# Nine-stage hybrid block: the first heads' score stacks built on TensorE in the three softmax stages

## Chip, cores and metric

One Trainium2 chip, eight cores. The program runs on all eight at once; core c works on batch element c mod 4, so each of the four sequences is handled by two cores. They do the same work up to the last softmax attention, in which each takes half of the queries. The metric is the device time of one execution in microseconds, that of the slowest core. A core has five engines with instruction lists of their own: TensorE (PE in the profile; PEld is its weight load), VectorE (DVE), ScalarE (ACT), GpSimd (POOL) and SyncE (SP, which here only issues DMAs). Semaphores order them.

## The reference

Eight residual blocks on x of shape (4, 512, 128), each on a layernorm of its input. The change is in the three with softmax:

```python
# L0_attn_a: 16 heads of 8 channels, q and k normalised per head
q, k, v = split(x @ w_qkv)                     # (B, H, S, 8) each
q, k = _layernorm(q, q_gamma, q_beta), _layernorm(k, k_gamma, k_beta)
out = softmax(q @ k.T / sqrt(8)) @ v           # no mask
# L0_attn_b: through 32 latent channels, causal
Q, K, V = (x @ W_dq) @ W_uq, (x @ W_dkv) @ W_uk, (x @ W_dkv) @ W_uv
# L1_attn_b: plain causal attention, 16 heads of 8 channels
Q, K, V = einsum('bsm,qhkm->qbhsk', x, w_qkv)
# L0_ffn (runs twice): 6 layers of windowed local attention + GELU feed-forward
x = attn_layer(shift_tokens(x), Wqkv[i], q_scale[i], k_scale[i], Wo[i]) + x
x = ffn_layer(shift_tokens(x), ln_g[i], ln_b[i], W1[i], b1[i], W2[i], b2[i]) + x
```

The order is L0_attn_a, L0_ffn, L0_attn_b, L0_ffn again, L1_attn_a (linear attention), L1_ffn, L1_attn_b, L1_ffn.

## The kernel before

One program runs nine stages one after the other: loading and transposing x; `small_attention` of kind "norm" (L0_attn_a); `local_block` (six layers); `small_attention` of kind "latent" (L0_attn_b); `local_block`; `linear_attention`; `swiglu`; `split_attention` (L1_attn_b); `swiglu`. Every stage is a generator for each engine; a step number k, counted from `FIRST` (about -33) up, sets the order in which an engine's instructions stand. Step k = 0 holds the scores of head 0.

**A softmax stage.** The projected queries and keys (channels on partitions, positions along the row) are cut into three bf16 pieces by ACT, with DVE forming the rest in between (`cut_pieces`). A head's scores are one bf16 matmul over a stack of 72 rows, which pairs the three pieces of eight query channels (`qs`) with those of the keys (`ks`). To make the stacks, SP stores the three pieces in HBM (`store_cut`; semaphore `cut_stored`) and then loads them back in the order of the stacks (`stack_keys`, `stack_queries`, in slices of heads, `STACK_HEADS`). Head h's scores run at step h; DVE takes each row's maximum (L1592, in the split stage L2047). Every four heads PE transposes the maxima, ACT copies them (`mf`), POOL cuts them, SP loads them as three more rows of `qs`. `LAG` steps later (9; 11 in the split stage) the turned scores, with the maximum subtracted in the matmul, go to ACT's exponential and then to the product with the values. So the first turned score stands behind all the scores of heads 0 to 9.

**The norm stage does more.** It forms for each of the six local layers the product `wvo[l]` of Wv and Wo, which both local blocks use: PE turns Wv (TURN, eight transposes, L1376), ACT and DVE keep it, PE multiplies (LOWER and UPPER, 16 matmuls each, L1395), ACT stores 1 MB (L1416). `PRODUCT_STEPS` places the 18 parts: layers 0 to 2 before the first score, layers 3 to 5 at k = 3 to 8. SP loads the weights (`load_weights`, 512 KB of Wqkv and 512 KB of Wo for a layer): four layers at `FIRST`, two between the slices of stacks. The first turned score (k = 9) is in PE's order behind UPPER of layer 5.

Also in the norm stage: the entry's layernorm is done along partitions, by a centring matmul, ACT's Square, a variance matmul, ACT's Ln and Exp and a DVE product into `hb` (L1616). At `FIRST` ACT issues eight small DMAs, the four gammas and betas (`gb`) and `layer_rows`, the feed-forward's small vectors of all layers, which PE transposes into bank `FFC` (L1269) for the local blocks. POOL sets the stacks' constant rows (`ks`, `qs`, `va`).

**The split stage** makes its queries, keys and values one after the other through one bank, and picks this core's half of the queries with the mask `mine` (`choose`).

Of the kernel before, what the change touches and what calls it, by code (L numbers as in the profile page):

```python
# [13 lines left out]
P = 128  # L14
# [18 lines left out]
NORM_SCALE = 2.0 ** 16  # L33

# [70 lines left out]
class Core:  # L105


    def __init__(self, nc, ctx, d):
# [7 lines left out]
        self.ident16 = sb(ctx, "ident16", [P, P], BF16)  # L116
        self.mean_w = sb(ctx, "mean_w", [P, P])
# [79 lines left out]
def load_and_transpose(core):  # L197
# [4 lines left out]
    xt = core.region(*LOCAL_AHEAD)("xt", [P, TB, P])  # L202
# [15 lines left out]
    def tensor(pe):  # L218
        pe.wait_ge(loaded_id.sem, 16)
        pe.wait_ge(loaded.sem, 16)  # L220
        for t in range(TB):
            last = pe.transpose(core.ps[:, 0, t * P:t * P + P], xt[:, t, :], core.ident[:, :])
        last.then_inc(turned.sem, 1)

        pe.wait_ge(moved.sem, 1)
        pe.wait_ge(centring_loaded.sem, 16)
        pe.wait_ge(made.sem, CONSTS)
        yield
# [5 lines left out]
    def vector(dve):  # L234
        dve.memset(core.z[64:P, 0:1], 0.0)
        dve.memset(core.za[64:P, 0:1], 0.0)
        dve.wait_ge(loaded_id.sem, 16)
        dve.tensor_copy(core.ident16[:, :], core.ident[:, :])
        dve.wait_ge(turned.sem, 1)
        dve.tensor_copy(core.x[:, :], core.ps[:, 0, :]).then_inc(moved.sem, 1)  # L240
        yield

    turned.leave(1)
# [738 lines left out]
STORE_STEPS = (2, 3, 4, 8, 9, 10)  # L982
STACK_HEADS = (slice(0, 2), slice(2, 6), slice(6, 11), slice(11, 16))
EARLY_PRODUCTS = 3
LOADED_EARLY = 4
PRODUCT_STEPS = [-20, -18, -17, -16, -14, -14, -13, -12, -11, 3, 4, 4, 5, 6, 6, 7, 8, 8]


def small_attention(core, kind, local=None, source=None):
# [20 lines left out]
    else:  # L1010
# [3 lines left out]
    ACT_STACKS = 2 if kind == "norm" else len(STACK_HEADS)  # L1014
# [16 lines left out]
    ld_stack = ev("sa_ld_low", "sa_ld_high", "sa_ld_third", "sa_ld_fourth")  # L1031
    ld_small = ev("sa_ld_small")
    wv_turned, turned_act, turned_dve, vw_made, made_act, made_dve = ev(
        "wv_turned", "wv_turned_act", "wv_turned_dve", "vw_made", "vw_made_act", "vw_made_dve")
    ld_vw = ev(*(f"vw_ld_{l}" for l in range(DEPTH)))
    ffc_kept = ev("ffc_kept")
# [32 lines left out]
    def evictions_at(k):  # L1069

        return products_at(k) if k > -15 else [part for early in range(FIRST, -14) for part in products_at(early)] if k == -15 else []

    def made_late(l, what):

        return EARLY_PRODUCTS + 3 * (l - EARLY_PRODUCTS) + (2 if what == LOWER else 3)
# [7 lines left out]
    gb = ahead("gb", [P, 4])  # L1083
    raw = ahead("raw", [P, 5, P])
# [20 lines left out]
    if kind == "norm":  # L1105
        columns = [(0, 0, P), (1, P, P), (2, 2 * P, P)]
        columns += [(3 + 3 * half + j, 3 * P + half * FF + FF_AT[j], FF_ROWS[j]) for half in range(2) for j in range(3)]
        layer_rows = prep("layer_rows", [DEPTH, 3 * P + 2 * FF])
        FFC = ps[:, MISC_BANK, 0:9 * DEPTH].rearrange("p (i l) -> p i l", i=9)
# [9 lines left out]
    n_ld = {"norm": 2, "latent": 6}[kind]  # L1119

    def sync(sp):
# [27 lines left out]
        for k in range(FIRST, LAST):  # L1149
            if kind == "norm" and k == FIRST:  # L1150
                sp.dma_start(tmp[:, 0:3, :], d[f"{n}_w_qkv"].rearrange("p (s c) -> p s c", s=3)).then_inc(ld_w.sem, 16)
                sp.dma_start(mean8[:, :], d["mean_of_8"]).then_inc(ld_w.sem, 16)
                for l in range(LOADED_EARLY):
                    load_weights(l)
# [15 lines left out]
            if batch_at(k, 1) is not None:  # L1170
# [47 lines left out]
    def tensor(pe):  # L1218
# [10 lines left out]
        def prepare(k):  # L1229

            if batch_at(k, -10) is not None:
                if add_z:
                    local.projections_read(pe)
                for h, (cols, middle, _) in enumerate(LN_HALVES):
                    if add_z:
                        pe.wait_ge(x_summed.sem, x_summed.at(h + 1))
                    pe.matmul(middle, core.centring[:, :], x[:, cols], start=True, stop=True).then_inc(mean_mm.sem, 1)
            if batch_at(k, -9) is not None:
                for h, (cols, _, var) in enumerate(LN_HALVES):
                    pe.wait_ge(squared.sem, squared.at(h + 1))  # L1240
                    pe.matmul(var, core.mean_w[:, :], x1[:, 0, cols], start=True, stop=True).then_inc(var_mm.sem, 1)
            if batch_at(k, -7) is not None:
                pe.wait_ge(row_done.sem, row_done.at(2))
# [12 lines left out]
            if kind == "norm":  # L1256
                if batch_at(k, -5) is not None:
                    pe.wait_ge(ld_w.sem, ld_w.at(16 * n_ld))
# [6 lines left out]
                if batch_at(k, 3) is not None:  # L1265
                    pe.wait_ge(qk_normed.sem, qk_normed.at(2))
                    pe.wait_ge(ld_small.sem, ld_small.at(16 * 8))
                    for i, at, n_rows in columns:
                        last = pe.transpose(FFC[0:n_rows, i, :], layer_rows[:, at:at + n_rows], core.ident[0:DEPTH, 0:DEPTH])  # L1269
                    last.then_inc(prep_pe.sem, 1)  # L1270

        def scores(k, n_):
# [22 lines left out]
        def turned_scores(k, n_):  # L1295
# [22 lines left out]
        for k in range(FIRST, LAST):  # L1318
# [43 lines left out]
            prepare(k)  # L1362
            for what, l in products_at(k):
                late_ = l >= EARLY_PRODUCTS
                if what == TURN:
                    banks = (3, 4) if late_ else (0, 1)
                    pe.wait_ge(ld_vw[l].sem, ld_vw[l].at(32))
                    if l:
                        pe.wait_ge(turned_act.sem, turned_act.at(l))
                        pe.wait_ge(turned_dve.sem, turned_dve.at(min(l, EARLY_PRODUCTS)))  # L1370
                    if l == EARLY_PRODUCTS:
                        pe.wait_ge(made_dve.sem, made_dve.at(EARLY_PRODUCTS))
                    if l > EARLY_PRODUCTS:
                        pe.wait_ge(made_act.sem, made_act.at(made_late(l - 1, UPPER)))
# [1154 lines left out]
```

## Time and profile before

| what | us |
|---|---|
| median of 3 runs | 1198.49 |
| lowest, highest | 1194.83, 1202.29 |
| the profiled execution | 1194.47 |
| its span, slowest core (core 7) | 1192.7 |
| spans of the eight cores | 1180.8 to 1192.7 |
| granted TensorE clock, mean of each core | 0.938 to 0.952 |
| PE, DVE, ACT, POOL busy on core 7 | 1048.8, 855.7, 863.5, 607.3 |

The profiled execution is 4.0 us below the median and beside the lowest of the three. All rows below are of its slowest core, core 7, from its own start. There the norm stage runs from 0 to about 125 us, the latent one from about 561 to 637, the split one from about 1119 to 1180. Busy shares are means over stages with different limits; what a stage waits for is read from its own window. SPq and ACTq are the DMA queues' own issues: a long one is an issue that was held.

### The profile page before, as it was taken

The page shows a single profiled execution, that of the slowest core. Times are in us where ns is not written, and L with a number is a line of the kernel's source. Part 1 is how long each engine was busy: PE and PEld are TensorE (multiplying, and loading weights), DVE is VectorE, ACT ScalarE, POOL GpSimd, SP SyncE. Part 2 cuts the span into 40 slices and gives each one's busy share as a digit, 9 for nine tenths or more (in the row PEclk, how much of TensorE's full clock was granted, in tenths as well). Part 3 has the DMA queues.
Part 4 walks back from the last instruction along what each step waited for, and adds up shares of the span by engine and source line. Part 5 has one row for each costly group of instructions (what it writes and reads, how often), then busy time and mean ns, then how long its engine had stood idle before and what let it go on. Part 6 is the DMA issues. An engine that isn't in the chain of part 4 may idle for free.

```text
span 1192.7 us, 35037 instructions; the slowest of 8 cores (1180.8 to 1192.7 us)
## 1 busy us (share of the span) xinstructions
PE 1048.8 (88%) x14384; PEld 611.0 (51%) x14384; DVE 855.7 (72%) x1467; ACT 863.5 (72%) x2213; POOL 607.3 (51%) x504
## 2 busy tenths in 40 slices
PE   4788699999999899996597899999999999866667
PEld 2432246656666566664242465666665666543334
DVE  3772478888888798873463789888888889725252
ACT  2367369989999799994173699999998998944424
POOL 3011277766677776651022776676776676520010
PEclk9889799999999999995697999999999999979778
DMA  5662202020202100000322020201111100010020
GB/s 164 199 233 89 88 2 73 2 91 2 65 27 60 40 20 2 4 2 1 105 80 101 2 73 3 90 2 56 37 33 60 31 4 2 3 39 0 17 64 5
DMA packets 29367, 58.80 MB, mean 49 GB/s; under 512 B 4740, under 2 KB 21106, under 8 KB 25224
## 3 DMA queue, kind: packets, MB, share of 16 engines
q1 hardware_dynamic: 27176, 48.62, 12.7%
q10 hardware_dynamic: 2032, 7.94, 1.8%
q8 instruction: 114, 1.87, 0.6%
q14 instruction: 45, 0.37, 0.1%
HBM read 47.84 MB, written 8.59 MB: 47 GB/s over the span
## 4 chain that ended last, share of the span: by engine, by line
PE 50%; DVE 8%; ACT 4%; issue 2%; DMA 1%; SPq 1%; DVEq 0%; ACTq 0%; POOL 0%
PE ps L479 9%; PE ps L524 8%; PE ps L513 5%; PE ps L540 5%; PE ps L485 2%; PE ps L580 2%; PE ps L574 2%; PE ps L567 2%; PE ps L494 2%; PE ps L558 1%; PE ps L554 1%; DVE ssq L820 1%; DVE rb L814 1%; PE ps L1352 1%; PE ps L548 1%
## 5 line engine op out<-in xcount | busy, mean ns | idle before, releaser
L410 POOL TENSOR_TENSOR ra<-ra,rb 128x1024 f32<-128x1024 f32 x96 | 226.7, 2362 | 105.5 <-DVE rb L814 105.5
L524 PE MATMUL ps<-wvo,z 128*32 128x512 f32 x1536 | 214.0, 605 | 2.9 <-ACT vs L656 2.9
L479 PE MATMUL ps<-wq,z 128*128 128x512 f32 x384 | 186.4, 608 | 10.8 <-DVE rb L814 6.5
L421 POOL TENSOR_TENSOR qkr<-ra,inv 128x1024 f32<-128x1024 f32 x96 | 182.9, 1905 | 14.7 <-DVE pt L835 2.2
L677 ACT ACTIVATE pr<-ps,neg 128x64 f32<-128x64 f32 x768 | 169.4, 349 | 4.0 <-DVE neg L789 4.0
L806 DVE TENSOR_TENSOR ra<-ps,rope 128x1024 f32<-128x1024 f32 x96 | 117.0, 1219 | 73.2 <-ACT sq L648 73.2
L656 ACT ACTIVATE vs<-ps 128x512 f32<-128x512 f32 x192 | 113.2, 589 | 55.9 <-PE ps L524 55.4
L814 DVE TENSOR_TENSOR rb<-ps,rope 128x1024 f32<-128x1024 f32 x96 | 116.3, 1212 | 0.0
L820 DVE TENSOR_REDUCE ssq<-sq 128x16 f32<-128x1024 f32 x96 | 116.0, 1209 | 0.0
L648 ACT ACTIVATE sq<-ps 128x1024 f32<-128x1024 f32 x96 | 98.1, 1022 | 22.0 <-PE ps L479 21.9
L513 PEld LDWEIGHTS ps<-kt,qt 64*32 64x32 f32 x6144 | 89.9, 107 | 47.0 <-ACT ps L684 30.6
L429 POOL TENSOR_TENSOR pn<-pr,rden 128x512 f32<-128x512 f32 x96 | 100.1, 1043 | 17.8 <-DVE rden L795 17.6
L540 PE MATMUL ps<-vs,pt 128*32 128x128 f32 x2976 | 105.9, 279 | 2.9 <-issue 2.9
L513 PE MATMUL ps<-kt,qt 64*32 64x64 f32 x6144 | 105.4, 217 | 2.2 <-DVE kt L825 2.2
L479 PEld LDWEIGHTS ps<-wq,z 128*128 128x128 f32 x384 | 66.5, 193 | 65.7 <-issue 52.2
L540 PEld LDWEIGHTS ps<-vs,pt 128*32 128x32 f32 x2976 | 79.4, 111 | 15.1 <-issue 5.2
L414 POOL TENSOR_SCALAR ssq<-ssq 128x16 f32<-128x16 f32 x96 | 23.4, 244 | 122.4 <-DVE ssq L820 121.9
L789 DVE TENSOR_REDUCE neg<-ps 128x8 f32<-128x512 f32 x96 | 65.6, 684 | 26.9 <-PE ps L513 26.8
L1592 DVE TENSOR_REDUCE nm<-ps 128x1 f32<-128x512 f32 (+3 forms) x128 | 65.3, 582 | 21.0 <-PE ps L1291 20.7
L829 DVE TENSOR_REDUCE den<-pr 128x8 f32<-128x512 f32 x96 | 65.3, 681 | 5.1 <-ACT pr L677 3.7
L835 DVE STREAM_TRANSPOSE pt<-pn 128x512 f32<-128x512 f32 x96 | 67.7, 706 | 1.4
L485 PEld LDWEIGHTS ps<-ident,qkr 128*128 128x128 f32 x384 | 42.5, 141 | 46.4 <-issue 38.6
(294 smaller groups left out, 1943.8 us busy)
## 6 DMA issues: line engine op xcount, KB each, us to landing
wvo<-wvo_scratch SPq DMA_DIRECT2D x12, 1024.0 KB, 5.0
wq<-in_L_ffn_Wqkv SPq DMA_DIRECT2D x12, 1024.0 KB, 5.4
wvo_scratch<-pt ACTq DMA_DIRECT2D x6, 1024.0 KB, 7.5
w<-in_L_ffn_W SPq DMA_DIRECT2D x12, 341.0 KB
pt<-in_L_ffn_Wqkv SPq DMA_DIRECT2D x6, 512.0 KB, 9.4
pt<-in_L_ffn_Wo SPq DMA_DIRECT2D x6, 512.0 KB, 12.8
w<-in_L_ffn_W SPq DMA_DIRECT2D x12, 128.0 KB
ks<-split_key_pieces SPq DMA_DIRECT2D x6, 192.0 KB
```

Source lines behind the costliest of these rows:

```text
L410: pool.tensor_tensor(ra[:, m % 2, :, :], ra[:, m % 2, :, :], rb[:, :, :], ALU.add).then_inc(sum_done.sem, 1)
L421: pool.tensor_tensor(qkr[:, m % 2, :, :].rearrange("p s (h c) -> p (s h) c", c=HD), ra[:, m % 2, :, :].rearrange("p s (h c) -> p (s h) c", ...
L429: pool.tensor_tensor(pn[:, m % 2, :, :], pr[:, m % 2, :, :], rden[:, m % 2, :, None].to_broadcast([P, 8, KEYS]), ALU.mult).then_inc(pn_don ...
L479: pe.matmul(PJ[:, qk, :], z[:, tile_cols(n)], wq[l % 2][:, at:at + 512], start=True, stop=True).then_inc(pj_ready.sem, 1)
L513: last = pe.matmul(SB[32 * j:32 * j + 32, at:at + KEYS], qt[rows, m % 2, (2 * i + p) * TB + w, :], kt[rows, 4 * up + 2 * i + p, t * P + w ...
L524: last = pe.matmul(VP[32 * j:32 * j + 32, :], z[:, w * WIN:w * WIN + WIN], wvo[l % 2][:, j, :], start=True, stop=True)
L540: last = pe.matmul(PO[32 * w:32 * w + 32, t * P:t * P + P], pt[:, m % 2, i * TB + w, half, :], vs[:, v, 2 * up + i, :], start=up == 0 and ...
L656: act.activation(vs[:, w, :, :].rearrange("p u c -> p (u c)"), VP, ACT.Copy).then_inc(v_kept.sem, 1)
L677: last = act.activation(pr[:, m % 2, i, :], SB[:, i * KEYS:i * KEYS + KEYS], ACT.Exp, bias=neg[:, m % 2, i:i + 1])
L806: dve.tensor_tensor(ra[:, m % 2, :, :].rearrange("p s (h c) -> p s h c", c=HD), both, table, ALU.mult)
L814: dve.tensor_tensor(rb[:, :, :].rearrange("p s (h e c) -> p s h e c", h=8, e=2), swapped, table, ALU.mult).then_inc(rope_done.sem, 1)
L820: dve.tensor_reduce(ssq[:, m % 2, :], sq[:, :, :].rearrange("p s (h c) -> p (s h) c", c=HD), AX.X, ALU.add).then_inc(ss_done.sem, 1)
```

## The change

The heads' stacks are made in two ways. For the first heads (`BUILT` = 4 in norm and latent, `PICKED` = 6 in split) PE builds them from the cut pieces in SBUF: a bf16 selection matrix (`pick_queries`, `pick_keys`, set by DVE at the start) times a piece gives the 72 rows, three pieces accumulate in a PSUM bank, and copies bring them into `qs` (ACT) and `ks` (DVE; in split ACT from head 2 on). Heads 0 and 1 are built right behind the cuts (k = -16), later ones at k = 0 on. The other heads still go through HBM, in three slices of four heads (two of five in split, whose eight loads were twelve).

- Norm: the entry's layernorm goes by rows (DVE statistics on `xt`, ACT Ln and Exp on 128x4, DVE scaling into `xn`, PE transposes, ACT copies). The gammas and betas come by four small SP DMAs and a small matmul. SP issues all twelve weight loads at `FIRST`, and `layer_rows` behind the stacks; all 18 stack loads are SP's. All products go to k = 1 to 8, all their copies to ACT; TURN of a layer waits for UPPER's copy of the one before.
- Latent: SP loads all keys and slice 0 of the queries, ACT the two other slices.
- Split: queries, keys and values are projected in one go into banks 4, 6 and 7; keys are cut from PSUM without a copy first; the choice of `xs` moves behind the key copies.

```diff
-STORE_STEPS = (2, 3, 4, 8, 9, 10)
-STACK_HEADS = (slice(0, 2), slice(2, 6), slice(6, 11), slice(11, 16))
-LOADED_EARLY = 4
-PRODUCT_STEPS = [-20, -18, -17, -16, -14, -14, -13, -12, -11, 3, 4, 4, 5, 6, 6, 7, 8, 8]
+STORE_STEPS = (4, 5, 6, 7, 8, 9)
+STACK_HEADS = (slice(4, 8), slice(8, 12), slice(12, 16))
+PRODUCT_STEPS = [1, 2, 2, 3, 3, 4, 4, 5, 5, 6, 6, 6, 7, 7, 7, 8, 8, 8]
...
+        def build(h, p, s):
+            columns = core.pick_keys[:, h, 2 - p:74 - p] if s else core.pick_queries[:, h, 48 - SLOT * p:120 - SLOT * p]
+            mm = pe.matmul(ps[0:STACK, BUILD_BANKS[h % 2][s], :], columns, cut[:, p, s, :], start=p == 0, stop=p == PARTS - 1, skip_group_check=True)
...
+            if n_ == 0 and h < BUILT:
+                pe.wait_ge(queries_built.sem, queries_built.at(h + 1))
+                pe.wait_ge(keys_built.sem, keys_built.at(h + 1))
...
-                for l in range(LOADED_EARLY):
+                for col, name in enumerate(("q_gamma", "q_beta", "k_gamma", "k_beta")):
+                    sp.dma_start(gb_rows[:, col:col + 1], d[f"{n}_{name}"][:, None]).then_inc(ld_w.sem, 16)
+                for l in range(DEPTH):
                     load_weights(l)
...
                     stack_keys(i)
-                    if i >= ACT_STACKS:
+                    if i < SP_QUERIES:
                         stack_queries(i)
-                    if kind == "norm" and i >= 2:
-                        load_weights(LOADED_EARLY + i - 2)
+                if kind == "norm":
+                    for col, name in enumerate(("L0_ffn_ln_g", "L0_ffn_ln_b", "L0_ffn_b2")):
+                        sp.dma_start(layer_rows[:, col * P:col * P + P], d[name]).then_inc(ld_small.sem, 16)
+                    sp.dma_start(layer_rows[:, 3 * P:3 * P + 2 * FF], d["L0_ffn_b1"]).then_inc(ld_small.sem, 16)
...
-                if batch_at(k, 3) is not None:
-                    pe.wait_ge(qk_normed.sem, qk_normed.at(2))
-                    pe.wait_ge(ld_small.sem, ld_small.at(16 * 8))
+                if k == 3:
+                    pe.wait_ge(ld_small.sem, ld_small.at(16 * 4))
...
-    MEAN, VAR, NORM, QUERIES, KEYS_AT, CHOOSE, CUT = -26, -25, -24, -23, -22, -21, -16
+    MEAN, VAR, NORM, QUERIES, CUT, CHOOSE = -26, -25, -24, -23, -16, -15
```

SyncE in the norm stage. Before, from the first weight load to the last (`pt` holds the weights, `cut` the pieces):

```order
L1146 DMA pt_67<-in_L_ffn_Wqkv 128x1024
L1147 DMA pt_67<-in_L_ffn_Wo 128x8x128
L1124 DMA norm_pieces<-cut_62 128x2x512 [waits sa_piece_cut] x3
L1137 DMA ks_56<-norm_pieces 24x1x1024 [waits sa_prep_pool,sa_cut_stored,sa_ones_set]
L1137 DMA ks_56<-norm_pieces 24x1x1024 x2
L1137 DMA ks_56<-norm_pieces 24x1x2048 x3
L1137 DMA ks_56<-norm_pieces 24x1x2560 x3
L1130 DMA qs_63<-norm_pieces 24x1x2560 x3
L1146 DMA pt_67<-in_L_ffn_Wqkv 128x1024
L1147 DMA pt_67<-in_L_ffn_Wo 128x8x128
```

And after, from the last of its twelve weight loads on:

```order
L1159 DMA pt_68<-in_L_ffn_Wo 128x8x128
L1136 DMA norm_pieces<-cut_63 128x2x512 [waits sa_piece_cut] x3
L1149 DMA ks_57<-norm_pieces 24x1x2048 [waits sa_prep_pool,sa_cut_stored,sa_ones_set]
L1149 DMA ks_57<-norm_pieces 24x1x2048 x2
L1142 DMA qs_64<-norm_pieces 24x1x2048 x3
L1149 DMA ks_57<-norm_pieces 24x1x2048 x3
L1142 DMA qs_64<-norm_pieces 24x1x2048 x3
L1149 DMA ks_57<-norm_pieces 24x1x2048 x3
L1142 DMA qs_64<-norm_pieces 24x1x2048 x3
L1196 DMA layer_rows_73<-in_L_ffn_ln_g 6x128
L1196 DMA layer_rows_73<-in_L_ffn_ln_b 6x128
L1197 DMA layer_rows_73<-in_L_ffn_b 6x682
```

Every weight load now stands ahead of the stores of the pieces, and the loads of `layer_rows`, which ACT issued before, stand behind the last stack.

TensorE of the norm stage, around the transposes of `layer_rows`. Before, ahead of the first score (the last two rows are layer 2's TURN):

```order
L1395 MATMUL ps<-pt_67,out_68 128x128 [waits vw_made_dve,wv_turned_dve,wv_turned_act]
L1395 MATMUL ps<-pt_67,out_68 128x128 x7
L1269 MATMUL ps<-ident,layer_rows_72 128x6 [waits sa_ld_small,sa_qk_normed]
L1269 MATMUL ps<-ident,layer_rows_72 128x6 x4
L1376 MATMUL ps<-ident,pt_67 128x128 [waits wv_turned_dve,wv_turned_act,vw_ld_2]
L1376 MATMUL ps<-ident,pt_67 128x128 x7
```

After, from LOWER and UPPER of layer 0 through head 3's scores to layer 1's parts:

```order
L1439 MATMUL ps<-pt_68,out_69 128x128 [waits wv_turned_act]
L1439 MATMUL ps<-pt_68,out_69 128x128 x7
L1340 MATMUL ps<-ks_57,qs_64 128x512 [waits sa_max_done,sa_keys_built,sa_queries_built]
L1340 MATMUL ps<-ks_57,qs_64 128x512 [waits sa_max_done] x3
L1293 MATMUL ps<-ident,layer_rows_73 128x6 [waits sa_ld_small]
L1293 MATMUL ps<-ident,layer_rows_73 128x6 x4
L1424 MATMUL ps<-ident,pt_68 128x128 [waits vw_made_act,vw_ld_1]
L1439 MATMUL ps<-pt_68,out_69 128x128 [waits vw_made_act,wv_turned_act]
L1340 MATMUL ps<-ks_57,qs_64 128x512 [waits sa_max_done,sa_ld_low]
```

The transposes that wait for `layer_rows` have moved from ahead of head 0 to behind head 3, and five layers' products stand behind them.

ScalarE behind the pieces of the norm stage, after (built queries of heads 0 and 1, the values, then heads 2 and 3):

```order
L1497 ACTIVATE qs_64<-ps 72x512 [waits sa_prep_pool,sa_built_mm] x2
L1452 ACTIVATE va_58<-ps 128x64x8 [waits sa_prep_pool,sa_v_mm]
L1497 ACTIVATE qs_64<-ps 72x512 [waits sa_built_mm,sa_prep_pool,sa_cut_stored]
L1497 ACTIVATE qs_64<-ps 72x512 [waits sa_prep_pool,sa_built_mm]
L1467 ACTIVATE out_69<-ps 128x1024 [waits wv_turned]
```

The wait for `cut_stored`, which stood ahead of ACT's stack loads, now stands ahead of head 2's copy, and layer 0's TURN waits for that copy.

## Rows read from the trace of the kernel before

**Rows 1.** The page: shares of the chain that ended last.
```profile
PE 50%; DVE 8%; ACT 4%; issue 2%; DMA 1%; SPq 1%; DVEq 0%; ACTq 0%; POOL 0%
```
**Rows 2.** Busy time by window: window, engines' busy us, granted clock, DMA share, GB/s.
```profile
10.00:15.00 5.00, 0.00 (x0) 0.00 (x0) 0.86 (x3) 0.00 (x0) 0.18 (x1) 1.00 0.87 267
...
1133.00:1144.00 11.00, 0.28 (x2) 0.22 (x3) 0.00 (x0) 0.00 (x0) 0.00 (x0) 0.50 0.38 120
```
**Rows 3.** Timeline of ScalarE, norm stage: start, duration, instruction, idle before.
```profile
16.12 0.66 ACT L1463 ACTIVATE x<-ps 128x256 f32<-128x256 f32 x2 [13.77 <-issue]
...
31.99 1.24 ACT L1440 ACTIVATE cut<-x 128x512 bf16<-128x512 f32 x2 [0.56 <-DVE x L1639]
...
54.55 1.02 ACT L1430 ACTIVATE out<-ps 128x1024 f32<-128x1024 f32 x1 [11.10 <-PE ps L1376]
```
**Rows 4.** Timeline of GpSimd at the start.
```profile
6.68 3.51 POOL L1202 MEMSET qs<- 64x4096 f32 x1
```
**Rows 5.** Timeline of VectorE at the start.
```profile
7.72 2.50 DVE L1558 TENSOR_SCALAR pt<-pt 128x32 f32<-128x32 f32 x1
```
**Rows 6.** Timeline of TensorE, norm stage.
```profile
20.11 2.07 PE L1254 MATMUL ps<-hb,w 128*128 128x512 f32 x2 [1.47 <-DVE hb L1616]
...
37.51 0.75 PE L1269 MATMUL ps<-ident,layer_rows 6*128 6x6 f32 x9
...
44.65 0.81 PE L1291 MATMUL ps<-ks,qs 128*128 128x512 bf16 x3 [1.37 <-issue]
...
53.38 1.13 PE L1376 MATMUL ps<-ident,pt 128*128 128x128 f32 x8
...
55.84 2.06 PE L1395 MATMUL ps<-pt,out 64*128 64x128 f32 x32
...
76.46 0.38 PE L1314 MATMUL ps<-qs,ks 128*128 128x512 bf16 x1 [0.99 <-ACT pt L1532]
```
**Rows 7.** Timeline of SyncE's queue, norm stage: weights, stores, stack loads.
```profile
5.46 5.58 SPq L1146 DMA_DIRECT2D pt<-in_L_ffn_Wqkv  x1
...
15.23 0.68 SPq L1147 DMA_DIRECT2D pt<-in_L_ffn_Wo  x1
29.85 3.76 SPq L1124 DMA_DIRECT2D norm_pieces<-cut  x3
35.46 6.48 SPq L1137 DMA_DIRECT2D ks<-norm_pieces  x9
...
45.67 5.85 SPq L1137 DMA_DIRECT2D ks<-norm_pieces  x3
```
**Rows 8.** DMA issues of the first 60 us: KB each, median us from issue to landing.
```profile
pt<-in_L_ffn_Wo SPq DMA_DIRECT2D x6, 512.0 KB, 12.8
...
norm_pieces<-cut SPq DMA_DIRECT2D x3, 256.0 KB, 2.1
```
**Rows 9.** Timeline of TensorE, latent stage: first scores of heads 0, 2 and 4.
```profile
582.82 0.29 PE L1290 MATMUL ps<-cmask,ident 128*128 128x128 bf16 x1 [8.67 <-DMA ks<-latent_pieces]
...
588.13 0.23 PE L1290 MATMUL ps<-cmask,ident 128*128 128x128 bf16 x1 [1.97 <-DMA ks<-latent_pieces]
...
590.96 0.31 PE L1290 MATMUL ps<-cmask,ident 128*128 128x128 bf16 x1
```
**Rows 10.** Timeline of ScalarE, split stage: copy of the keys, last cut.
```profile
1127.40 0.60 ACT L1990 ACTIVATE key<-ps 128x512 f32<-128x512 f32 x1 [4.83 <-PE ps L1917]
...
1130.97 0.63 ACT L1999 ACTIVATE key_cut<-key_rest 128x512 bf16<-128x512 f32 x1 [0.45 <-DVE key_rest L2039]
```
**Rows 11.** Timeline of TensorE, split stage: queries, first score.
```profile
1123.09 1.12 PE L1914 MATMUL ps<-hb,w 128*128 128x512 f32 x2 [1.86 <-DVE hb L2028]
...
1143.72 0.40 PE L1871 MATMUL ps<-cmask,ident 128*128 128x256 bf16 x1 [13.59 <-DMA qs<-split_query_pieces]
...
1143.91 0.63 PE L1872 MATMUL ps<-ks,qs 128*128 128x512 bf16 x1
```
**Rows 12.** Timeline of VectorE, split stage: row maxima.
```profile
1144.58 5.29 DVE L2047 TENSOR_REDUCE nm<-ps 128x1 f32<-128x512 f32 x10 [13.64 <-PE ps L1872]
```

More of the change, by code:

```diff
@@ L201, in load_and_transpose @@
     centring_loaded = core.events("ld_centring")
-    xt = core.region(*LOCAL_AHEAD)("xt", [P, TB, P])
+    picks_made = core.events("picks_made")
+    core.entry = (loaded, loaded_id, turned, moved, picks_made)
+    xt = core.xt = core.region(*LOCAL_AHEAD)("xt", [P, TB, P])
+    core.x_loaded = loaded
     CONSTS = 4
@@ L1067, in slot, with built_at, built_count, made @@
         return (h + 6) % RING
[L1069 to L1075, printed above, removed]
+    def built_at(k):
+        return (0, 1) if k == -16 else (k + 2,) if 0 <= k < BUILT - 2 else ()
+    def built_count(h, s):
+        return 2 * s + h + 1 if h < 2 else 2 * h + s + 1
+    def made(l, what):
+        return 3 * l + (2 if what == LOWER else 3)
     ahead, prep = core.region(*SMALL_AHEAD), core.region(*(SMALL_MAIN if kind == "norm" else LOCAL))
@@ L1118, in small_attention @@
     by_head = lambda a: a.rearrange("p s (h c) -> p s h c", c=SD)
-    n_ld = {"norm": 2, "latent": 6}[kind]
+    n_ld = {"norm": 6, "latent": 6}[kind]
+    loaded, loaded_id, turned_x, moved_x, picks_made = core.entry
     def sync(sp):
@@ L1389, in tensor @@
-                if l == 0 and what == UPPER:
-                    pe.wait_ge(qk_ln.sem, qk_ln.at(2))
+                if what == LOWER:
+                    if l:
+                        pe.wait_ge(made_act.sem, made_act.at(made(l - 1, LOWER)))
+                    else:
+                        pe.wait_ge(v_kept.sem, v_kept.at(1))
+                        pe.wait_ge(queries_built.sem, queries_built.at(BUILT))
                 for c in range(what - LOWER, 8, 2):
@@ L1529, in scalar @@
                         act.activation(wvo[l][:, i, :], ps[:, bank, :], ACT.Copy).then_inc(made_act.sem, 1)
-                if what == UPPER and l >= EARLY_PRODUCTS:
+                if what == UPPER:
                     act.wait_ge(vw_made.sem, vw_made.at(2 * l + 2))
@@ L1652, in vector @@
                 dve.tensor_copy(core.ffc[0:FF_ROWS[2], 8, :], FFC[0:FF_ROWS[2], 8, :]).then_inc(ffc_kept.sem, 1)
-            for what, l in evictions_at(k):
-                if what == TURN and 0 < l < EARLY_PRODUCTS:
-                    keep_turned(l)
-                if what == UPPER and l < EARLY_PRODUCTS:
-                    dve.wait_ge(vw_made.sem, vw_made.at(2 * l + 2))
-                    dve.tensor_copy(wvo[l][:, 2:4, :], ps[:, 4:6, :]).then_inc(made_dve.sem, 1)
             yield
```

317 lines of the change are left out of this document (203 added, 114 removed).

## The prediction

> **What bounds the kernel now.** The chain of waits comes first: half of it is TensorE [rows 1]. The three softmax stages are some 262 of the 1193 us, and the change leaves the rest alone, so I read the busy time by window there. TensorE does nothing from 10 to 15 us while the DMA engines move 267 GB/s, and 0.28 us in the 11 us before the split stage's first score, at half the clock [rows 2]. Each of these stages opens with a chain that no other work hides, and closes with a part paced by TensorE, ScalarE and VectorE that stays as it is. What counts is therefore one time in each stage: when the turned scores can start (norm), or when a head is reached that is paced as before (latent, split). A gain ahead of that time counts only as far as nothing holds this one point.
>
> In the norm stage four things stand in a row. ScalarE reaches its first Square at 16.12 after 13.77 us in which it only issued [rows 3]. VectorE's weight preparation, 32 columns, takes 2.50 us and ends at 10.22, just when GpSimd's fill of `qs` ends (6.68 + 3.51 = 10.19) [rows 4, 5]. The query projection starts at 20.11, the first score at 44.65, the first turned score at 76.46 [rows 6]. SP spends the time between in issues that are held, in stores and in stack loads [rows 7].
>
> **Norm, the entry.** ScalarE issues no DMA any more. The row statistics need only `xt`. The scaling into `xn` is a TENSOR_SCALAR like the one of 2.50 us, so I let it end when that did, at 10.2, and add three more small ones, the transposes and one ScalarE copy of 0.6: projections at about 12.2, 8 us earlier. From the projection to the end of the last cut took 13.1 us (20.11 to 31.99 + 1.24, rows 3 and 6); without the early product's copies 12.7, so the cuts end at 24.9. Two last build products and a copy of some 0.7 us follow: first score at about 26.2 instead of 44.65. The Trainium skill's page "SBUF — State Buffer" (Who interferes with whom) says that copies, casts and tensor_scalar in a two-port mode and GpSimd lock each other out for whole instructions. The trace agrees with its 2.50 us; without the lock the projections would start at about 9.5. Nothing below hangs on the difference.
>
> **Norm, what holds it again.** Head 2's query copy on ScalarE, and with it layer 0's TURN, waits for the stored pieces (call this time C); the transposes of `layer_rows` behind head 3's scores wait for loads that SP issues behind all 18 stack loads. Both depend on SP, which must first issue twelve weight loads instead of eight. Issues of weights are held (5.58 us for one), and the eighth is out at 15.9 [rows 7]; 12.8 us to landing, the median [rows 8], gives 28.7. Four loads of 512 KB more are 2.1 MB, at 267 GB/s [rows 2] 7.9 us: the weights land at about 36.6. The stores are in the same queue. I take it that they land behind the weights, since a stack load issued behind one layer's weights was held too (5.85 us for three, where nine took 6.48) [rows 7]. With 2.1 us for a store [rows 8] and three of them, C is about 39.5. The lower end is no queueing: stack loads began 2.2 us after the last cut (35.46 against 33.23), and with the last weight issued by some 27 us (15.9 + 7.9 and a margin) C = 29.5. The upper end is 43, another 3.5 us for a slow engine of the sixteen.
>
> On this point the skill's page "DMA: Bandwidth & Descriptors" (Queues, rings and completion order) says that SP has one row of rings, one on each DMA engine, and that an engine takes the descriptors of a ring in order. By it C is 39.5, without it 29.5; the held issues agree, though no row shows a store behind weights.
>
> From C: 18 loads at 0.72 (6.48 / 9, rows 7) are 13.0; four of `layer_rows` at 0.5, an estimate from that row since they are smaller, 2.0; landing 2.1. The transposes can start at C + 17.1 = 56.6. TensorE was done with head 3 at about 46 (39.5, then a copy, layer 0's 1.13 + 1.02 + 2.06 and two heads' scores) and stands for 10.6 us. Behind the wait come 0.75 for the transposes and layers 1 to 5. A layer is a chain now, since TURN waits for UPPER's copy: TURN 1.13, copy 1.02, LOWER and UPPER 2.06 [rows 3, 6], another copy of the same size, 1.02, and three handovers of 0.15, the estimate that makes 5.7; the scores of heads 4 to 8 add about 0.8 each that doesn't lie under a copy. 5 x 6.5 = 32.5. First turned score at 56.6 + 0.75 + 32.5 = 89.9, **13.4 us later** than 76.46. The gain of 18.5 at the first score is lost because four heads' scores need nothing, while five layers' products are now behind the wait instead of three. Bounds for a layer: 5.7, with all scores under copies, and 7.7, which is (76.46 - 53.38) / 3 for layers 3 to 5 of before with all waits [rows 6]. With C they give 76 to 99, so -0.6 to +23.
>
> Nothing behind the first turned score changes: the rest of the stage, some 48.5 us, is moved as a whole. The selection matrices cost two fills at the start, under the wait for `xt`, and two copies behind the weight preparation, under the projections; if that cover were gone they would cost about 1 us.
>
> **Latent.** The last cut is where it was. The first score waited for a DMA until 582.82 and head 2 until 588.13, head 4 ran at 590.96 [rows 9]. Built heads start some 5.8 us earlier, but head 4 now waits for slice 0. By 588.13 the slices of heads 0 to 5 were in, 864 KB, half on each queue. Slice 0 is 576 KB, all on SP, with ScalarE's other queries beside it: SP's share is 144 KB more than the 432 KB of its six loads before. If these cost in proportion (8 us of transfer for 432 KB) it lands at 590.8, if both queues' traffic were shared freely at 586. I take 589.4, nearer to the first since the queues share engines: **-1.5**, between -6 and 0.
>
> **Split.** The first cut waited for the key copy at 1127.40 [rows 10], which waited for the shared bank. With three banks it starts when the queries are chosen: 1123.09 + 1.12 plus about 1.0 for the choice is 1125.25, 2.65 earlier than 1127.90, and the last cut ends at 1128.95 instead of 1131.60 [rows 10, 11]. Built keys of head 0 are in at 1130.2. Steps 0 to 3 each begin with a build, 2304 columns; at half the clock 256 columns take 0.19 (1143.72 to 1143.91, rows 11), so 1.8 us, half of that at full clock; scores are paced by two maxima of 0.53 [rows 12]. Two slow steps of 2.9 and two of 1.6 to 2.0, then two heads of 1.06: head 6 at about 1141.5, before at 1143.72 + 6 x 1.06 = 1150.1. Its four loads can't be much later than the six of before, which took 12.1 us from the last cut to the first score: 1141.1. **-9**, between -6 (copies and builds in a row at every step) and -11 (full clock throughout).
>
> **Sum.** Against the profiled execution, 1194.5 + 13.4 - 1.5 - 9 = 1197.4. That execution is 4.0 below the median of 1198.5, so 1201.4, rounded to 1201: no change that can be told, since about 1% (12 us) is what a measurement of this kernel tells from none.
>
> **Rivals.**
> 1. The stores don't queue behind the weights. Against it are the held issues; for it that a store's 256 KB came in 2.1 us when nothing was ahead. C = 29.5, transposes at 46.6, first turned at 79.9: +3.4, total 1187.4, by the median **1191**.
> 2. Both holds fall away: early stores, and `layer_rows` landing between the stacks. Then products run from about 30: 6 x 6.5 from 31 is 70, -6 at the norm stage; total 1178, by the median **1182**, the only case that is faster by over 1%. SP's order speaks against it: 18 issues at 0.72 stand ahead.
> 3. Slower: TensorE has idled, the clock is lower, and each of the five layers costs 7.7 with C at 43. First turned at 99, +23; total 1207, by the median **1211**. It decides from a norm loss of 22.5 us on. For it speaks the half clock after the split stage's idle time [rows 2]; against it that the chain's copies are ScalarE's.
> 4. The change doesn't do in the split stage what it says: builds wait for copies at every step and head 6 comes at 1148, -2 instead of -9: **1208**.
>
> **How the numbers follow.** Forecast 0.52 (1194 to 1208), first rival 0.18, second 0.10, third 0.13, fourth 0.07. Faster by over 1%: the second and a third of the first, 0.17; slower by over 1%: the third, and 0.05 from the ends of forecast and fourth, 0.18; the rest 0.65. The range takes in the first rival with some margin and the third: 1186 to 1214.
>
> **What would show it.** In the changed kernel's timelines: first score near 26 in the norm stage; ScalarE's copy of head 2 at C, 39.5 or 29.5; TensorE waiting some 10 us for `layer_rows` ahead of L1293; first turned score near 90; in the latent stage head 4 waiting for a DMA until about 589; in the split stage head 6 near 1141 without a wait for DMA. The forecast is wrong if TensorE doesn't wait ahead of L1293, or if a layer's products take clearly less than 5.7 us.

## The result and the profile after

The changed kernel took 1185.07 us (median of 4 runs, 1182.02 to 1186.52) where the kernel before took 1196.66 beside it: a ratio of 0.9894, with a 95% interval of 0.9868 to 0.9919. It is faster by 12.6 us; the forecast was 1201, and the range began at 1186. The profiled execution took 1186.52, its slowest core (core 0) 1184.7. Times below are of single cores where rows are shown, else medians of the eight cores of a profiled execution.

The norm stage on TensorE of core 0 (start, duration, instruction, idle before), which answers to [rows 6]:

```profile
12.31 2.05 PE L1279 MATMUL ps<-hb,w 128*128 128x512 f32 x2 [0.26 <-DVE gb L1681]
...
26.30 0.81 PE L1340 MATMUL ps<-ks,qs 128*128 128x512 bf16 x3 [0.66 <-DVE ks L1594]
...
48.35 1.19 PE L1293 MATMUL ps<-ident,layer_rows 6*128 6x6 f32 x9 [9.17 <-DMA layer_rows<-in_L_ffn_b]
49.47 1.97 PE L1424 MATMUL ps<-ident,pt 128*128 128x128 f32 x8
...
71.24 0.39 PE L1340 MATMUL ps<-ks,qs 128*128 128x512 bf16 x1 [0.35 <-DVE nm L1653]
71.47 1.04 PE L1424 MATMUL ps<-ident,pt 128*128 128x128 f32 x8
73.62 2.06 PE L1439 MATMUL ps<-pt,out 64*128 64x128 f32 x32 [1.11 <-ACT out L1467]
...
77.07 1.04 PE L1424 MATMUL ps<-ident,pt 128*128 128x128 f32 x8
...
82.58 0.38 PE L1363 MATMUL ps<-qs,ks 128*128 128x512 bf16 x1 [1.30 <-ACT pt L1575]
```

The projections start 8 us earlier than on core 7 before and the first score 18 (21.7 in the medians of the eight cores), and then TensorE stands 9.17 us for `layer_rows`, as forecast. Layer 1's step behind it, from one TURN to the next, takes 10.68 us (49.47 to 60.15), the later ones 5.5 to 5.8 (71.47 to 77.07, for example), and the first turned score comes at 82.58. Layer 1's step is long because the granted clock fell while TensorE stood (window, busy us of PE, PEld, DVE, ACT and POOL, granted clock, DMA share, GB/s):

```profile
40.00:45.00 5.00, 0.00 (x0) 0.00 (x0) 0.52 (x1) 0.00 (x0) 0.00 (x0) 0.65 0.44 144
...
50.00:55.00 5.00, 3.89 (x25) 2.95 (x23) 0.00 (x0) 1.35 (x2) 0.00 (x0) 0.50 0.00 0
...
60.00:65.00 5.00, 4.45 (x46) 3.30 (x47) 2.53 (x5) 2.28 (x5) 0.00 (x0) 1.00 0.54 215
```

Of the two levels, 2.4 and 1.2 GHz, the lower one (0.50) was granted during the wait and until the work behind it had run for some 10 us; TURN took 1.97 us there and 1.04 to 1.07 later.

ScalarE's copy of head 2 on the same core, which waits for the stored pieces, and SyncE's queue [rows 3, 7]:

```profile
32.54 1.07 ACT L1497 ACTIVATE qs<-ps 72x512 bf16<-72x512 f32 x2 [6.12 <-DMA norm_pieces<-cut]
```

```profile
21.05 0.48 SPq L1159 DMA_DIRECT2D pt<-in_L_ffn_Wo  x1
22.00 3.87 SPq L1136 DMA_DIRECT2D norm_pieces<-cut  x3
32.54 2.14 SPq L1149 DMA_DIRECT2D ks<-norm_pieces  x3
...
42.85 1.99 SPq L1142 DMA_DIRECT2D qs<-norm_pieces  x3
44.88 0.47 SPq L1196 DMA_DIRECT2D layer_rows<-in_L_ffn_ln_g  x1
```

The last of twelve weight loads is out at 21.5 (the eighth of before at 15.9), and the pieces are stored at 32.5, C in the prediction, not at 39.5. The windows of core 0 tell why [rows 2]:

```profile
15.00:20.00 5.00, 3.69 (x7) 1.23 (x5) 0.71 (x2) 2.73 (x5) 0.00 (x0) 1.00 1.02 299
20.00:25.00 5.00, 4.11 (x18) 1.62 (x18) 4.17 (x7) 4.41 (x8) 0.00 (x0) 1.00 1.01 264
25.00:30.00 5.00, 3.73 (x15) 1.41 (x15) 4.54 (x8) 1.42 (x3) 0.00 (x0) 1.00 0.96 303
30.00:35.00 5.00, 3.40 (x18) 1.87 (x18) 3.38 (x6) 1.74 (x3) 0.00 (x0) 1.00 0.26 77
```

The DMA engines are full until 30 us (on cores 5 and 7 until 32). The last weight load, issued at 21.05, took 8.9 us to land (KB, us from issue to landing):

```profile
pt<-in_L_ffn_Wo SPq DMA_DIRECT2D x1, 512.0 KB, 8.9
```

So the weights are in at 30.0, 6.6 us sooner than I worked out. In the median of the cores they are in at 31.1, and C comes 2.0 to 2.6 us behind the last landing on every core.

TensorE of core 7 in the split stage [rows 11], from the projections to head 0 and then the start of head 6:

```profile
1123.45 1.13 PE L2024 MATMUL ps<-hb,w 128*128 128x512 f32 x2 [1.85 <-DVE hb L2141]
...
1130.66 0.49 PE L1944 MATMUL ps<-query_cut,pick_queries 128*72 128x256 bf16 x3 [0.66 <-DVE ks L2156]
1130.98 0.81 PE L1944 MATMUL ps<-key_cut,pick_keys 128*72 128x512 bf16 x3
1131.63 0.27 PE L1981 MATMUL ps<-cmask,ident 128*128 128x256 bf16 x1
...
1138.81 0.27 PE L1981 MATMUL ps<-cmask,ident 128*128 128x256 bf16 x1
```

No head waits for a load. The projections are 0.36 later than before, and head 6 is at 1138.8. The clock is full, by the window of the same core (on cores 0 and 1 it is 0.81 there, on the other five 1.00):

```profile
1131.00:1137.00 6.00, 6.00 (x41) 3.97 (x38) 4.21 (x10) 3.89 (x8) 0.00 (x0) 1.00 0.45 121
```

In the latent stage of core 7 [rows 9] the first score follows the copy of the built keys, and head 4 has a short wait for slice 0:

```profile
583.99 0.22 PE L1339 MATMUL ps<-cmask,ident 128*128 128x128 bf16 x1 [0.47 <-DVE ks L1594]
...
592.38 0.23 PE L1339 MATMUL ps<-cmask,ident 128*128 128x128 bf16 x1 [1.26 <-DMA qs<-latent_pieces]
```

Stage by stage, as medians of the eight cores: first turned score of the norm stage 78.35 before, 82.8 after, +4.45; from the norm stage's first output projection (L1361 before, L1412 after), which stands near its end, to the latent stage's first turned score 472.3 and 468.65, -3.65; from the latent stage's first output projection to the split stage's first turned score 516.5 and 507.05, -9.45. The sum of -8.65 stands beside -9.6 in the median span of the two profiled executions. The time fell by 12.6 (9.7 to 15.8 by its interval); what these marks leave of it is not located.

### The profile page after: what moved, and what is told of

It reads as the page before. It is cut to its first block, busy times and chain, and to the rows that moved or that the text cites. A ratio compares the mean times of both kernels' runs of the same rounds, so it can differ in the third digit from the quotient of the medians.

```text
span 1184.7 us, 35247 instructions; the slowest of 8 cores (1173.5 to 1184.7 us)
## 1 busy us (share of the span) xinstructions
PE 1059.4 (89%) x14448; PEld 620.3 (52%) x14466; DVE 859.5 (73%) x1486; ACT 874.1 (74%) x2234; POOL 607.5 (51%) x504
## 3 DMA queue, kind: packets, MB, share of 16 engines
q1 hardware_dynamic: 27264, 47.83, 12.8%
## 4 chain that ended last, share of the span: by engine, by line
PE 51%; DVE 8%; ACT 4%; issue 2%; ACTq 0%; DVEq 0%; POOL 0%
PE ps L482 9%; PE ps L527 8%; PE ps L516 5%; PE ps L543 5%; PE ps L488 2%; PE ps L583 2%; PE ps L577 2%; PE ps L570 2%; PE ps L497 2%; PE ps L561 1%; PE ps L557 1%; DVE ssq L823 1%; DVE rb L817 1%; DVE nm L1653 1%; PE ps L2051 1%
## 5 line engine op out<-in xcount | busy, mean ns | idle before, releaser
L424 POOL TENSOR_TENSOR qkr<-ra,inv 128x1024 f32<-128x1024 f32 x96 | 182.9, 1905 | 12.8
L516 PEld LDWEIGHTS ps<-kt,qt 64*32 64x32 f32 x6144 | 89.9, 107 | 46.9 <-ACT ps L687 31.3
L651 ACT ACTIVATE sq<-ps 128x1024 f32<-128x1024 f32 x96 | 97.9, 1020 | 21.5 <-PE ps L482 21.3
L543 PEld LDWEIGHTS ps<-vs,pt 128*32 128x32 f32 x2976 | 79.4, 111 | 11.7 <-issue 1.9
L792 DVE TENSOR_REDUCE neg<-ps 128x8 f32<-128x512 f32 x96 | 65.7, 684 | 26.9 <-PE ps L516 26.8
L1653 DVE TENSOR_REDUCE nm<-ps 128x1 f32<-128x512 f32 (+3 forms) x128 | 65.5, 580 | 24.2 <-PE ps L1340 13.4
```

The lines of the kernel that those rows point to most:

```text
L424: pool.tensor_tensor(qkr[:, m % 2, :, :].rearrange("p s (h c) -> p (s h) c", c=HD), ra[:, m % 2, :, :].rearrange("p s (h c) -> p (s h) c", ...
L516: last = pe.matmul(SB[32 * j:32 * j + 32, at:at + KEYS], qt[rows, m % 2, (2 * i + p) * TB + w, :], kt[rows, 4 * up + 2 * i + p, t * P + w ...
L543: last = pe.matmul(PO[32 * w:32 * w + 32, t * P:t * P + P], pt[:, m % 2, i * TB + w, half, :], vs[:, v, 2 * up + i, :], start=up == 0 and ...
```

## The experiments

**One stage alone.** Three kernels with one changed stage each, the other two as before.

> The kernel before with the changed split stage alone (its selection matrices are set at the start). Theory (most of the gain of the whole change is here, since no head waits for a load any more): the first turned score of the split stage 10 us nearer to the end of the latent stage, the time 9 to 11 us below the kernel before, about 1186. Rival (the stages share the gain evenly, or the gain of the whole comes from the clock): 5 us or less.

Measured: ratio 0.9907 (0.9873 to 0.9941), 11 us faster. From the latent stage's first output projection to the first turned score 505.95 against 516.5. The split stage gives nearly all of the gain.

> The kernel before with the changed latent stage alone. Theory (the first score 3 to 6 us earlier, then head 4 waits for slice 0): the first turned score of the latent stage 2 to 3.5 us nearer to the end of the norm stage, the time 1.5 to 3 us lower, about 1194. Rival (head 4's wait takes all of it): no difference in the latent stage's first turned score, 1196.

Measured: ratio 0.9985 (0.9964 to 1.0007), some 2 us and not clear of nothing; the stage's first turned score is 1.35 nearer to the norm stage's output projection, less than expected of its marks.

> The norm stage and the entry as changed, the latent and the split stage as before. Theory (the norm stage alone loses: first score 21.7 us earlier, first turned score later): first turned score at about 82.8 us against 78.4 in the median of the cores before, the time 4 to 5 us above the kernel before, about 1201. Rival (the changed norm stage is neutral or a gain, through the clock or what follows): within 2 us of the kernel before, or below it.

Measured: ratio 1.0006 (0.9986 to 1.0026), so between 1.7 us faster and 3.1 slower. The first turned score came at 83.25, as the theory said, yet the time doesn't show the 4.9 us: the rival holds for the time. Part of it is the baseline: the two kernels above, whose norm stage is the one of before, had 79.4 and 79.85 in the median, so the norm stage's loss is 3.4 to 4.9 us. And the time is that of the slowest core: the latest first turned score among the eight was 81.4 before, 82.0 and 83.3 in those two, and 84.4 here, so 1.1 to 3.0 later only. That this is the reason is argued, not shown.

The three ratios together give 0.9898, beside 0.9894 for the whole.

**The wait for `layer_rows`.** Its four loads ahead of the weights:

```diff
+                for col, name in enumerate(("L0_ffn_ln_g", "L0_ffn_ln_b", "L0_ffn_b2")):
+                    sp.dma_start(layer_rows[:, col * P:col * P + P], d[name]).then_inc(ld_small.sem, 16)
+                sp.dma_start(layer_rows[:, 3 * P:3 * P + 2 * FF], d["L0_ffn_b1"]).then_inc(ld_small.sem, 16)
                 for l in range(DEPTH):
                     load_weights(l)
...
-                    for col, name in enumerate(("L0_ffn_ln_g", "L0_ffn_ln_b", "L0_ffn_b2")):
-                        sp.dma_start(layer_rows[:, col * P:col * P + P], d[name]).then_inc(ld_small.sem, 16)
-                    sp.dma_start(layer_rows[:, 3 * P:3 * P + 2 * FF], d["L0_ffn_b1"]).then_inc(ld_small.sem, 16)
```

> The changed kernel with the four loads of layer_rows issued by SP ahead of the weights instead of behind the stacks; nothing else moves. Theory (TensorE is held by layer_rows at head 3): the wait ahead of the transposes, 9.1 us in the median of the cores, goes; the first turned score of the norm stage comes at about 73.7 us instead of 82.8, and the time falls by 8 to 10 us to about 1176. Rival (the wait only covers another one behind it: slice 0 of the stacks, or the chain of the products is later anyway): the first turned score moves by less than 4 us, and TensorE waits for a stack load at head 4 instead.

Measured: ratio 0.9794 (0.9767 to 0.9821), 1173.4 us, 11.7 below the changed kernel's own median; first turned score 71.55. On TensorE of core 0 of this kernel nothing waits for a load ahead of the transposes:

```profile
39.63 0.74 PE L1292 MATMUL ps<-ident,layer_rows 6*128 6x6 f32 x9
40.30 1.09 PE L1423 MATMUL ps<-ident,pt 128*128 128x128 f32 x8
...
69.91 0.38 PE L1362 MATMUL ps<-qs,ks 128*128 128x512 bf16 x1 [1.30 <-ACT pt L1574]
```

The theory holds, and on this core no other wait took its place; on cores 1, 3, 5 and 7 layer 0's TURN starts 0.4 to 2.1 us later than in the changed kernel, which takes back part of it. The transposes come 8.7 us earlier in the median and the first turned score 11.25, so the hold cost some 2.5 us more than the wait. On core 0 this is the clock: from the transposes to layer 2's TURN it took 11.80 us in the changed kernel (48.35 to 60.15) and takes 7.85 here, where the clock stays at 1.00, and from there to the first turned score 22.43 in both.

```profile
40.00:45.00 5.00, 3.89 (x36) 2.53 (x35) 2.32 (x8) 2.24 (x4) 0.00 (x0) 1.00 0.44 141
```

**What sets C: the queue or the engines.**

```diff
-                    store_cut(0, p)
+                    if kind != "norm":
+                        store_cut(0, p)
...
+                if kind == "norm":
+                    act.wait_ge(piece_cut.sem, piece_cut.at(2 * p + 2))
+                    act.dma_start(pieces[:, p].rearrange("s r t -> r s t"), cut[:, p, :, :]).then_inc(cut_stored.sem, 16)
```

> The changed kernel with the three stores of the norm stage's pieces issued by ScalarE on its own queue, each right behind its cut, instead of by SP behind the twelve weight loads. Theory (a store waits for the weights because it stands behind them in SP's queue): the stores land 2 to 4 us after the last cut (24.5), C falls from 33.0 to 27 to 29, the transposes of layer_rows start at about 44.5 instead of 49.2, the first turned score at about 78, the time falls by 4 to 5 us. Rival (the DMA engines are full with weights until 31, and any store waits for them): C stays at 32 to 33 and the time where it is.

Measured: C 32.2 instead of 33.1, first turned score 81.55, ratio 0.9865 (0.9838 to 0.9892), which overlaps the changed kernel's. ScalarE of core 0 of this kernel:

```profile
21.92 0.41 ACTq L1488 DMA_DIRECT2D norm_pieces<-cut  x1
...
25.21 0.37 ACTq L1488 DMA_DIRECT2D norm_pieces<-cut  x1
...
32.39 1.07 ACT L1501 ACTIVATE qs<-ps 72x512 bf16<-72x512 f32 x2 [5.15 <-DMA norm_pieces<-cut]
```

The stores are issued from 21.92 to 25.21 with no weight ahead of them in their queue, and the three are in only at 32.4. The DMA share of core 0 is 0.94 and 1.01 from 20 to 25 and 25 to 30 us. The order of landing did change: on six cores the stores now land 0.5 to 1.2 us ahead of the last weight load, which itself lands 1.4 us later in the median (32.5, 31.1 in the changed kernel). The rival holds: the engines are full with the same bytes in either order, and the place in SP's queue is worth some 1 us.

```diff
-                for l in range(DEPTH):
+                for l in range(4):
                     load_weights(l)
...
+            if kind == "norm" and batch_at(k, 1) is not None:
+                for l in range(4, DEPTH):
+                    load_weights(l)
```

> The changed kernel with the weights of layers 4 and 5 issued behind the stacks and layer_rows instead of ahead of the stores. Theory (C is the end of the weights' traffic): with eight loads instead of twelve ahead C falls from 33.0 to about 27.5, the transposes start at about 43.7, the first turned score comes at about 77.5 and the time falls by 5 us; layer 4's TURN, due some 20 us after the transposes, doesn't wait for its weights. Rival (stores and the loads behind them take that long by themselves): C stays at 32 to 33; or the late weights make TURN of layer 4 or 5 wait and the gain is lost.

Measured: ratio 0.985 (0.9818 to 0.9882), which overlaps the changed kernel's, C 26.8, transposes at 43.45, first turned score 77.55. No TURN waited for a weight. With two layers' weights (2.1 MB) fewer ahead C falls by 6.3 us, so the weights did hold it. But they don't set the 26.8: here the engines of core 0 are below full from 20 us on, and C comes 2.2 to 2.8 us behind the end of the last cut on every core. The 6.3 us are therefore not the time that 2.1 MB take.

```profile
15.00:20.00 5.00, 3.75 (x14) 1.75 (x12) 1.84 (x3) 3.82 (x6) 0.00 (x0) 1.00 0.96 283
20.00:25.00 5.00, 3.67 (x12) 0.87 (x12) 3.71 (x8) 4.44 (x8) 0.00 (x0) 1.00 0.49 162
```

> Both edits: layer_rows ahead of the weights, the weights of layers 4 and 5 behind the stacks. Theory (two holds, one behind the other, C and layer_rows, then a chain of products of 5.6 us a layer): the first turned score at about 68 us instead of 82.8, the time lower by 14 to 15 us, about 1170. Rival (something else ends the wait then): the gain is that of the better of the two single edits, 9 us at most.

Measured: ratio 0.977 (0.9738 to 0.9802), 1169.4 us, first turned score 69.05. The theory holds but for 1 us: the gain at the first turned score is 13.75 us. The single edits add up to 16.5 (11.25 and 5.25), as most of what the earlier C gave alone was an earlier `layer_rows`. With `layer_rows` out of the way C moves layer 0's TURN by 2.6 us in the median (34.25 to 31.65), and on core 0 that TURN now follows the builds without a wait. In time the gain over e1, some 3 us by the ratios, is within the intervals.

**What the 5.6 us of a step are.** Four kernels on top of that one: two bank pairs in turn, so that TURN waits for LOWER's copy and not for UPPER's (e5; an odd layer's TURN and UPPER are then copied in two parts); TURN one step earlier, ahead of a head's scores (e7); both (e6); both with the late weights behind slice 0 (e8).

```diff
-                        pe.wait_ge(made_act.sem, made_act.at(made(l - 1, UPPER)))
+                        pe.wait_ge(made_act.sem, made_act.at(made(l - 1, LOWER)))
...
-                banks = (5, 7) if what == LOWER else (3, 4)
+                banks = PAIRS[(l + (what == LOWER)) % 2]
```

```diff
-PRODUCT_STEPS = [1, 2, 2, 3, 3, 4, 4, 5, 5, 6, 6, 6, 7, 7, 7, 8, 8, 8]
+PRODUCT_STEPS = [1, 2, 2, 2, 3, 4, 4, 5, 5, 5, 6, 6, 6, 7, 7, 7, 8, 8]
```

> The kernel with both earlier edits (layer_rows ahead of the weights, the weights of layers 4 and 5 behind the stacks), and the products' bank pairs changed about: an odd layer's TURN and UPPER use the pair that LOWER used, so TURN waits for LOWER's copy of the layer before instead of UPPER's. Theory (with the holds gone the norm stage's bound is the chain of the products, 5.6 us a layer, of which the copy of UPPER ahead of TURN is 1.2): a layer takes about 4.4 us, the first turned score comes at 62 to 64 us instead of 69, the time falls by 5 to 6 us to about 1164. Rival (ScalarE's four copies, the maxima on VectorE or the stack loads hold it): the first turned score moves by less than 2 us.

Measured: first turned score 67.85, 1.2 earlier, ratio 0.9769 (0.9729 to 0.9809), as without; the steps behind layer 1's take 5.6 to 5.8 us as before. The rival's number holds; which of its reasons, if any, this run doesn't show.

> TURN one step earlier, with the bank pairs of the changed kernel, so that TURN still waits for UPPER's copy of the layer before. Theory of TensorE's order: the copy that was covered by the scores (UPPER's, 1.2) is now bare and the one that was bare (TURN's, 1.1) is covered: no gain, first turned score within 1.5 us of the 69.1 of the kernel without it, same time. Rival (the chain of the products with the scores beside it costs 5.2 plus handovers in any order, and moving TURN ahead of the scores is enough): the first turned score at 64 to 66 us.

Measured: first turned score 68.1, ratio 0.9751 (0.9722 to 0.9781): no gain clear of the intervals, and steps of 5.74 us, as TensorE's order would have it.

> The kernel with the two bank pairs, and TURN of a layer one step earlier, so that TensorE's order is TURN, a head's scores, LOWER, UPPER. Theory (the 5.6 us of a step are TensorE's list in its order: scores 1.55, TURN 1.04, an uncovered copy of 1.1, LOWER and UPPER 2.06): with the copy of TURN beside the scores and UPPER's beside TURN a step takes about 4.7 us, the first turned score comes at 63 to 64 us instead of 67.9, the time falls by 4 to 5 us to about 1165. Rival (the copies on ScalarE or the maxima on VectorE pace a step at 5.6): within 1.5 us of 67.9.

Measured: first turned score 66.85 in the median, ratio 0.9769 (0.9741 to 0.9796). The median hides two kinds of cores. All had steps of 4.8 us up to layer 4's TURN, but for one of 6.7 (layer 1 to 2). Four went on to a first turned score at 62.8 to 63.9; the other four waited for layer 5's weights, as core 3, and came at 69.8 to 73.4:

```profile
52.08 1.06 PE L1427 MATMUL ps<-ident,pt 128*128 128x128 f32 x8 [0.38 <-ACT pt L1579]
65.72 1.97 PE L1427 MATMUL ps<-ident,pt 128*128 128x128 f32 x8 [9.20 <-DMA pt<-in_L_ffn_Wo]
```

> As the kernel with the bank pairs and the order, but the weights of layers 4 and 5 are issued behind slice 0 of the stacks instead of behind all three slices and so 8 us earlier. Theory (steps of 4.8 us, then nothing but layer 5's weights held half the cores): first turned score at 63 to 65 us on all eight cores, the time 3 to 6 us below 1169, about 1164. Rival (the weights only move the wait: slices 1 and 2 of the stacks, now behind 2 MB, make head 8 wait, or the DMA engines' total is the limit): first turned score still at 67 or later in the median, time within 2 us of 1169.

Measured: first turned score at 63.1 to 64.0 on seven cores, 67.0 on one; ratio 0.974 (0.9704 to 0.9775), 1166.9 us. On core 0 the TURNs stand 4.8 us apart:

```profile
48.40 1.07 PE L1427 MATMUL ps<-ident,pt 128*128 128x128 f32 x8 [0.38 <-ACT pt L1579]
...
53.23 1.07 PE L1427 MATMUL ps<-ident,pt 128*128 128x128 f32 x8 [0.38 <-ACT pt L1579]
```

The step is what TensorE's order makes it: scores 1.55, TURN 1.04, LOWER and UPPER 2.06, and the one copy that has nothing beside it. The time, 2 us lower than e6's, is within the intervals: the steps are shown by the rows, their worth in time is not. On the one late core, core 7, the turned scores waited 5.15 us for the rows of the maxima. Their loads, behind the stacks that the weights had pushed back, were issued at 49.66 there and at 44.92 on core 0; what took the rest of the time is not shown. This version and e4 both beat both kernels, by 2.6% and 2.3% of the time before.

## Why the prediction was wrong, step by step

- **Entry of the norm stage: right.** Projections 12.3 (12.2 forecast), first score 26.0 (26.2). VectorE's four scalings took 4.25 us and ended at 10.9, with GpSimd's fill of `qs` ending at 10.3. The 32-column TENSOR_SCALAR that took 2.50 us beside that fill [rows 5] now stands behind it and took 0.18. The trace agrees here with the lock that the Trainium skill's page "SBUF — State Buffer" (Who interferes with whom) states.
- **C: the step that failed.** I took 28.7 for the landing of eight loads and put four more behind it with their full 7.9 us, which gave 36.6 for the weights and 39.5 for C; measured 31.1 and 33.1. The 28.7 was right for the kernel before: its eighth load, issued at 15.23, took 12.8 us and landed at 28.0 on core 7.

```profile
pt<-in_L_ffn_Wo SPq DMA_DIRECT2D x1, 512.0 KB, 12.8
```

But the engines were not busy until then, by the windows of that core:

```profile
20.00:25.00 5.00, 4.89 (x6) 2.10 (x7) 0.06 (x1) 1.20 (x2) 0.00 (x0) 1.00 0.44 129
25.00:30.00 5.00, 3.88 (x19) 2.26 (x17) 3.00 (x6) 4.25 (x7) 0.00 (x0) 1.00 0.06 21
```

The share was 0.32 from 20 to 28 us, so some 5.4 us of full engines lay idle ahead of that landing. The four loads went into this room: in the changed kernel the share stays near 1.00 (0.95 to 0.99 on the eight cores from 10 to 30 us), and on core 7 twelve loads are in at 32.0, 4.0 us behind the eight of before and not 7.9. The idle share gives 7.9 - 5.4 = 2.5, an estimate. The step counted a landing time as if the engines worked until it. That is 6.4 of the 13.4 us charged to the norm stage.
- **What C is: half right.** It is held by the weights (e3), but I gave SP's queue as the reason. In the changed kernel C comes behind the last weight on every core, as the order in a ring by the Trainium skill's page "DMA: Bandwidth & Descriptors" (Queues, rings and completion order) would have it. Yet stores from the other queue, which land ahead of that weight on six cores, come only 1 us earlier (e2): what holds them is the bytes on the same engines.
- **The wait for `layer_rows`: right in length, its price too small.** 9.1 us (10.6 forecast). Taking it away gave 11.25 us (e1), since the clock was at 0.50 behind it; the half clock stood in the third rival, not in the forecast.
- **From the transposes to the first turned score: 33.4 us (33.3), right by luck.** The forecast was 0.75 for the transposes and five equal steps of 6.5. On core 0 transposes and layer 1's step took 11.80 at the lower clock instead of 7.25, and the four steps behind it 22.43 instead of 26.0, so two errors of some 4 us cancel. The steps are shorter because I counted UPPER's copy in the chain and 0.8 of the scores beside it; the scores take 1.55 and cover that copy (e5, e6, e7).
- **The comparison: off by 1.9.** I set 89.9 against core 7's 76.46. The median of the eight cores was 78.35, and 75.6 the earliest, so the same loss looked larger than it was. With C, this and 0.65 us less between C and the first turned score, +13.4 becomes +4.45; in the time of the norm stage alone it is between -1.7 and +3.1.
- **Latent: size a little low.** -1.5 forecast, -3.65 in the whole by its marks, some -2 alone and not clear of nothing. Head 4 waits for slice 0, 1.26 us.
- **Split: right mechanism, size a little low.** -9 forecast, -9.45 by its marks, -11 alone. I let two steps run at half the clock as before; TensorE had built stacks instead of idling, and core 7 had the full clock there. Head 6 came at 1138.8, not 1141.5.

The first rival, early stores, would have given 1191. It did not occur; C came between its 29.5 and the forecast's 39.5. The time came nearest to the second rival's 1182, but not its mechanism: TensorE did wait for `layer_rows`. With the measured +4.45 in the forecast's sum it gives 1192, faster but by less than 1%; the latent and the split stage gave 2.6 us more than forecast, and some 5 us of the distance to 1185 stay without a named step, of which 1.8 are the kernel before itself (1196.7 beside the changed one, 1198.5 in the forecast).

## What to carry to other kernels

When loads are moved ahead of a short transfer that others wait for, cost the hold by the bytes ahead over the rate of full engines in a window of the same stage. A landing time is not the time at which the engines become free: look at their share in the windows ahead of it before more traffic is added behind it. Small loads that a whole engine waits for belong ahead of the large ones: four loads of 3 to 16 KB behind 18 others cost this kernel 11.7 us, part of it through the clock that fell while TensorE stood. And read a chain in the order in which the engine stands: a copy that has other work beside it is free, so taking it out buys nothing until the order gives the bare copy something to lie beside.

## What was not expected of the hardware

- In e2 three stores issued by ScalarE at 21.9 to 25.2 with nothing else in its queue were in at 32.4, as late as those behind twelve weight loads on SP: with the 16 engines busy (DMA share 0.94 to 1.01 from 20 to 30 us) the queue made 1 us of difference.
- Behind the 9.17 us in which TensorE stood in the norm stage the granted clock stayed at 0.50 until about 58 us, and the same work took 11.80 us instead of the 7.85 of e1 at 1.00.
- In e6 cores 1, 3, 5 and 7 waited 5.25 to 9.2 us for the last weights, cores 0, 2, 4 and 6 at most 1.1. The same loads on the same instructions landed later on every odd core; why stays open.
- On core 7 the split stage's first scores ran at the granted clock 1.00 behind builds; the kernel before entered them at 0.50 behind an idle TensorE [rows 2].
